# Filler products of the identity on TensorE in the first slots of an attention and expert layer

## The diff under test

A helper `idle` issues products of the identity with itself (f32, 128x128) into a PSUM bank that holds nothing at the time; no instruction reads them. It is called four times: 2 products before the first transposes, with the wait for the constants now ahead of the wait for the small weights; 10 in slot -1 behind the spread of the maximum; 8 at the start of slot 0 ahead of the transposes of the next chunk; and 7 behind these, ahead of the stack.

```diff
@@ -542,8 +542,14 @@
+            def idle(bank, n):
+
+                for _ in range(n):
+                    nc.tensor.matmul(bank[:, 0:P], ident, ident, start=True, stop=True)
+
+            pe.wait_ge(const_in[0], 16)
+            idle(FB1, 2)
             pe.wait_ge(const_in[2], 32)
-            pe.wait_ge(const_in[0], 16)
             for k in range(KT):
                 last = nc.tensor.transpose(A0[0:HD, k * P:(k + 1) * P], rawG1[:, k, :], ident)
@@ -672,6 +678,8 @@
+                if isinstance(t, int) and t == 0:
+                    idle(FB1, 8)
                 if "project" in on:
                     pe.wait_ge(xs_ready, n + 1)
@@ -706,6 +714,8 @@
                     last.then_inc(rowsT_ready, 1)
+                if isinstance(t, int) and t == 0:
+                    idle(FB1, 7)
                 if "attend" in on:
                     pe.wait_ge(stacked, 3 * t + 3)
@@ -748,6 +758,7 @@
                     if isinstance(n, int) and n == 0:
                         pe.wait_ge(set_max, 1)
                         spread(A2[:, 0:P], pmax[:, 0:1]).then_inc(set_all, 1)
+                        idle(FB1, 10)
                         pe.wait_ge(set_lo, SET_SPLIT[0])
```

## The program it belongs to

```python
# x: (8, 512, 256)
def attention(x):
    q, k = rotate(silu(x @ Wq)), rotate(silu(x @ Wk))
    v = x @ Wv
    # per chunk of 128: scores = (q k^T) * decay; o = scores v + (q * decay_q) S; S = lam^128 S + (k * decay_k)^T v
    o = lightning_attn(q, k, v)
    o = group_rmsnorm(o * sigmoid(x @ Wg1 @ Wg2)) * norm_weight
    return o @ Wo

def ffn(x):
    scores, experts = softmax_of_top2(x @ router_w)
    combined = sum(scores[k] * (silu(g) * u) @ w2[experts[k]] for k in (0, 1))   # g, u = split(x @ w1[experts[k]])
    return combined + (silu(x @ w_gate) * (x @ w_up)) @ w_down

x = x + layernorm(attention(layernorm(x)))
x = x + layernorm(ffn(layernorm(x)))
```

## The kernel as it stood

| what | value |
|---|---|
| median of 3 runs | 1002.97 us (1000.88 to 1003.39) |
| the profiled execution | 1004.12 us, span 1002.0 us |
| TensorE matmul busy, whole span | 888.5 us (89%) |
| 0 to 62 us: TensorE busy, granted clock | 33.00 us, 0.86 |
| 62 to 100 us: TensorE busy, granted clock | 28.27 us, 0.73 |
| 100 to 600 us: TensorE busy, granted clock | 480.75 us, 0.99 |
| 600 to 640 us: TensorE busy, granted clock | 30.59 us, 0.94 |
| 640 to 985 us: TensorE busy, granted clock | 315.89 us, 0.96 |

### Its profile

How to read it: one execution, slowest core, us unless ns; L and a number is a source line. 1 busy time by engine, 2 the same in 40 slices (tenths; PEclk the granted TensorE clock), 3 DMA queues, 4 the chain that set the end, 5 groups by cost and what they waited for, 6 DMA issues and landing times. The chain is left out here.

```text
span 1002.0 us, 27637 instructions
## 1 busy us (share of the span) xinstructions
PE 888.5 (89%) x7892; PEld 634.5 (63%) x7893; DVE 668.1 (67%) x1876; ACT 559.0 (56%) x1123; POOL 582.6 (58%) x580
## 2 busy tenths in 40 slices
PE   3676999999999999999999977899999999999910
PEld 1344777767767767777777756566666666666610
DVE  4678889898888888888988875344444444444445
ACT  3656767667667667666676633344444444444424
POOL 2344656757667676577677653355555555555447
PEclk9777999999999999999999989999999999999965
DMA  8112213222213222233132211563434343434374
GB/s 311 49 38 65 80 59 93 84 72 92 80 53 85 78 68 74 68 79 94 42 100 77 68 39 28 141 138 57 61 55 61 55 63 53 60 55 60 41 191 165
DMA packets 84532, 80.97 MB, mean 81 GB/s; under 512 B 29168, under 2 KB 77440, under 8 KB 84320
## 3 DMA queue, kind: packets, MB, share of 16 engines
q1 hardware_dynamic: 68768, 61.56, 21.1%
q0 software_dynamic: 15712, 18.76, 11.8%
HBM read 54.06 MB, written 27.30 MB: 81 GB/s over the span
## 5 line engine op out<-in xcount | busy, mean ns | idle before, releaser
L541 PE MATMUL bank<-w1s,eT 128*128 x852 | 195.5, 379 | 3.5 <-DVE eT L1525 3.5
L541 PE MATMUL bank<-rT,wF 128*128 128x256 f16 x1536 | 186.2, 274 | 2.0 <-DVE sg L1192 1.8
L1704 POOL DMA_INDIRECT shared_d<-res,sidx x71 | 112.9, 1590 | 120.2 <-DMA shared_d<-res,sidx 105.3
L1544 DVE SCALAR_TENSOR_TENSOR eg<-bank,exp_scale,eg 128x512 f32<-128x512 f32 x71 | 53.3, 751 | 168.4 <-PE bank L541 164.8
L541 PEld LDWEIGHTS bank<-rT,wF 128*128 128x128 f16 x1536 | 144.7, 98 | 26.7 <-DVE sg L1192 4.9
L541 PEld LDWEIGHTS bank<-w1s,eT 128*128 128x128 f16 x852 | 83.2, 98 | 89.4 <-issue 4.2
L541 PE MATMUL bank<-w2s,eaT 128*128 x852 | 104.7, 273 | 0.5 <-issue 0.5
L541 PE MATMUL bank<-wA,xT 128*128 128x512 f16 x384 | 99.6, 399 | 4.9 <-DVE wA L1168 4.9
L1277 DVE SCALAR_TENSOR_TENSOR sd<-bank,sc,c 128x512 f32<-128x512 f32 x128 | 91.3, 745 | 17.5 <-PE bank L639 17.3
L1623 POOL TENSOR_TENSOR rcs<-qk,c 128x1024 f32<-128x1024 f32 x32 | 75.6, 2362 | 42.2 <-ACT qk L1004 42.1
L541 PE MATMUL bank<-wF,aT 128*128 128x256 f16 x768 | 93.2, 281 | 7.4 <-DVE aT L1183 6.4
(11 more groups left out here) (201 smaller groups left out, 1680.6 us busy)
## 6 DMA issues: line engine op xcount, KB each, us to landing
stage<-in_L_ffn_w SPq DMA_DIRECT2D x48, 512.0 KB, 3.7
xin<-in_L_attn_x SPq DMA_DIRECT2D x32, 128.0 KB, 2.9
res_d<-x SPq DMA_DIRECT2D x32, 128.0 KB, 2.2
rows_d<-rows SPq DMA_DIRECT2D x32, 128.0 KB, 1.8
shared_d<-ysh SPq DMA_DIRECT2D x32, 128.0 KB, 2.3
cx<-res_d SPq DMA_DIRECT2D x8, 512.0 KB, 4.4
cs<-shared_d SPq DMA_DIRECT2D x8, 512.0 KB, 6.0
out<-cs SPq DMA_DIRECT2D x8, 512.0 KB, 2.9
```

The lines of the kernel that those rows point to most:

```text
L541: last = nc.tensor.matmul(bank, left, right, start=i == 0, stop=i == len(steps) - 1)
L1544: nc.vector.scalar_tensor_tensor(eg[:, i % 2, :], (A1, A3)[i % 2][:, :], exp_scale[:, bass.ds(e, 1), 2:3].rearrange("p a b -> p (a b)"), e ...
L1704: nc.gpsimd.indirect_dma_start(out=shared_d[:, :], in_=res[k][:, :], in_offset=None, out_offset=bass.IndirectOffsetOnAxis(ap=sidx[k][:, 0: ...
```

## Timing with the edit

The kernel needs nearly the same time, 0.45% more.

The changed kernel took 1006.93 us in the median (1004.31 to 1011.97, 13 runs) where the kernel before took 1002.65 us (1000.88 to 1004.98, 13 runs): a ratio of 1.0045, 95% interval 1.0031 to 1.0059. The profiled execution of the changed kernel spans 1005.1 us, against 1002.0 us before.

A forecast was written before the change was run, and what follows sets the result against it. TensorE was taken not to bound the opening, since it waits twice for VectorE. Gains of 0.9 us before the first activation and 1.0 us in slot 0, about 2 us in all, gave 1000.8 us, range 998.6 to 1002.8.

The forecast's parts named there:

- Later slots start that much earlier and the PE-bound middle keeps it: Slots after the opening: the gain of about 2 us in all, 0.2%, is carried through to the end.
- The clock in the first wait: Before the first projection: ten fillers raise the clock, ending near its release at 16.67 us; ScalarE's first activation starts 0.9 us earlier.
- The clock in slot 0: Second wait, 5.86 us: fifteen fillers, 4.35 us, hold the clock through slot 0; faster stack and projection win 1.0 us.
- one of its two sources: Slot 0: stack from 1.86 to near 1.05 us, projection to near 1.47 us; 0.8 + 1.27 us, about half hidden.
- The other side: Clock does not rise: ten fillers take 5.8 us, fifteen 8.7 us, overshooting by about 2.8 us; 1004.8 us; slower 0.07.

## Afterwards

### Why the prediction was wrong

The prediction was 1000.8 us, faster by about 2 us; the change made the kernel slower, 1006.93 us against 1002.65 us.

**The main cause.** The 27 fillers made TensorE's program longer by 107 instructions. This moved the points at which its code is fetched, and fetches then fell into 512 KB loads of expert weights for which ScalarE waits. In the fifth chunk's slot (slot 4) the load took 5.3 us with one 16 KB code packet in its time, instead of 3.7 us with none; ScalarE waited 1.90 us instead of 0.23 us, and TensorE behind it 1.34 us. Four such steps, of 1.45, 1.79, 0.25 and 1.64 us, make 5.1 us; the wait for the load is seen in the trace for the three large ones, and for the 0.25 us it was not traced. With 107 idle weight loads in the fillers' place the kernel took 1008.73 us, ratio 1.0048 to the kernel before, and its trace has the three large steps again (1.48, 1.79 and 1.87 us); it also lost 2.1 us ahead of slot 3, to matmuls at the lower clock, so its total is not the price of the fetches alone. With the fillers and 149 idle weight loads, 256 instructions in all, it took 1002.32 us, ratio 0.999, and no step is left. So the length of the program costs the time, and the fillers' own work does not. The Trainium skill, "Runtime: NRT & Kernel Launch", Instruction fetch mechanics, says that code comes in blocks of 16 KiB, 256 instructions, over a DMA queue of the sequencer's own. The traces agree: packets of 16 KB, 29 in 0.48 MB, and with 256 more instructions the steps are gone. The Trainium skill calls the cost of crossing from one block to the next "mostly hidden"; here each meeting with a load that was waited for cost up to 1.8 us, and the measurement decides.

**The step that failed.** "Later slots start that much earlier and the PE-bound middle keeps it" took for granted that nothing else changes behind the first slots. The slots did start earlier, by 1.9 us in slot 0 and still by 1.1 us in slot 3; then 5.1 us came in steps at places where the change has no line. Added instructions were counted by their run time alone, and not as code that must be fetched.

**The clock in the first wait: right, its gain in part by luck.** Ten fillers were expected to raise the clock on the way and end near the projection's release. They ended at 16.39 us (11.92 + 4.47), 0.63 us before the projection, whose twelve matmuls took 2.76 us instead of 4.78 us. The activation behind it was to start 0.9 us earlier, and it started 0.91 us earlier. That the two numbers meet is partly luck: counted from the projection's own start it came 1.27 us sooner (1.51 us instead of 2.78 us), and 0.36 us went back because the whole chain ahead started later. The two fillers at the very start are not shown to have cost this: their small weights landed at 5.07 us instead of 4.70 us, and the kernel with 107 idle weight loads and no filler starts its first transposes late as well, at 5.06 us instead of 4.75 us. In the kernel with the fillers and 149 idle weight loads these weights landed at 4.51 us and the transposes began only at 4.97 us, behind the two fillers, so there they cost some 0.4 us.

**The clock in slot 0: half right, its gain reached but not kept.** The fifteen fillers were to hold the clock through slot 0 and win 1.0 us there. They ended at 23.36 us, 3.26 us before the stack was released, and the granted clock fell inside that wait all the same, only later: 1.00 from 24 to 25 us, 0.80 from 26 to 27 us. The stack took 1.87 us, as before (1.86 us), where near 1.05 us was forecast. The following projection did take 1.47 us instead of 2.74 us, and the rotation on GpSimd behind it began 1.92 us earlier than before, against 0.91 us in the slot ahead: 1.0 us more, as forecast, though one of its two sources had failed. But 0.8 us of this was gone before the first step, with a lead of 1.51 us in slot 1 and 1.12 us in slot 3. Right behind the projection TensorE stood 0.95 us for VectorE, whose own chain ends last there; what took each part of the 0.8 us was not tested.

**The other side, as the prediction priced it: did not happen.** It had the kernel slower, at 1004.8 us, because the ten and the fifteen fillers would run at the lower clock and overshoot their waits. Neither set overshot.

**Argued and not shown.** How one 16 KB packet holds up a load of 512 KB: in slots 4 and 28 the code packet took 2.04 and 2.09 us, 90% of the load's packets were through some 2 us before its last one, and the tail moved at 27 GB/s. The last eight of the load's 128 packets, a sixteenth of it, went one at a time, and the first of them started as the code packet ended: at 106.44 us, with the code packet's end at 106.45 us, and in slot 28 at 526.39 and 526.41 us. The kernel with 107 idle weight loads shows the same (110.04 and 110.04 us, 531.02 and 531.03 us). That fits one of the core's 16 DMA engines being held by the code packet with its share of the load behind it; the trace does not say which engine carried which packet.

### What to carry to other kernels

Instructions that "cost nothing" because their engine is idle still lengthen its program, and everything behind them is fetched at other moments: when a small edit loses time in steps far from where it acts, look for the first late wait, ask which load it waits for, and see whether an instruction packet lies in that load's stretch. Two controls separate work from code: the same number of idle instructions without the work, and the work padded to a whole block of 256 instructions. Read the steps of both traces and not the totals alone, for idle instructions can change the clock or take time of their own. Padding is a control and a fragile remedy, since the next edit moves the fetches again; a load issued early enough to bear 2 us more would be the sturdier one, and was not tried here.

### What was not expected of the hardware

- A semaphore increment on TensorE's queue took 0.15 us each, back to back: fifty at the start moved its first transposes from 4.75 to 8.61 us. A hundred and seven weight loads of 32 columns took 2.97 us together, inside a wait of 4.90 us, and moved nothing: the projection stood 0.30 us later than before, and the spread ahead of them already 0.31 us.
- From 16 to 20 us the records grant a clock of 1.00 both before and after the change, yet the same matmuls there ran at 0.40 us each before and at 0.23 us (2.76 / 12) behind fillers. At the start of a run the duration of a known matmul tells the clock, and the record did not.
- From 237.2 to 526.6 us, the kernel before has no 16 KB code packet at all, while the loop over slots 8 to 27 repeats. The steps come in the slots that are written out, 4 and 28, and where the loop is entered, 8 and 12.
